# Cross-attention and mixture-of-experts kernel: block 1's transposed x in halves between quarters of the first weights, and a block's second statistics ahead of a unit's product

**Trace summary.** The page is one execution under the profiler, slowest core; times in us unless marked ns, Lnnn a source line. Parts: engine busy times, 40 slices in busy tenths (PEclk is TensorE's granted clock), DMA queues, the critical chain, the costliest instruction groups (busy, mean ns, idle before and its releaser), DMA issues.

```text
span 1059.2 us, 12225 instructions
## 1 busy us (share of the span) xinstructions
PE 1044.1 (99%) x4680; PEld 854.7 (81%) x4680; DVE 710.3 (67%) x1212; ACT 449.5 (42%) x653; POOL 50.4 (5%) x62
## 2 busy tenths in 40 slices
PE   7999999999999999999999999999999999999998
PEld 5787877877888888888888888788888888888887
DVE  7779687968484865848487684848556474838544
ACT  3763453564353343435344344525334442524430
POOL 2411121100000000000000000000000000000000
PEclk8999999999999999999999999999999999999999
DMA  9300104145141331514135446112021121112012
GB/s 319 131 25 26 80 21 159 59 120 159 59 136 44 100 100 60 159 60 138 41 100 179 150 128 231 48 40 80 20 80 41 60 60 60 41 40 76 24 41 80
DMA packets 88667, 94.73 MB, mean 89 GB/s; under 512 B 4384, under 2 KB 62880, under 8 KB 87712
## 3 DMA queue, kind: packets, MB, share of 16 engines
q1 hardware_dynamic: 87456, 90.73, 27.1%
q0 software_dynamic: 864, 3.15, 1.0%
q10 hardware_dynamic: 288, 0.07, 0.0%
HBM read 76.63 MB, written 17.30 MB: 89 GB/s over the span
## 4 chain that ended last, share of the span: by engine, by line
PE 87%; DVE 7%; ACT 2%; issue 2%; DMA 2%; POOL 0%; SPq 0%; DVEq 0%; POOLq 0%
PE gate_up L1593 15%; PE gate_up L1594 15%; PE gate_up L1595 15%; PE tiles L1480 10%; PE tiles L1482 10%; PE tiles L1481 10%; PE gate_up L1551 2%; PE gate_up L1552 2%; PE gate_up L1557 2%; PE tiles L1516 1%; DVE piece_lo L1163 1%; DMA wd_raw<-in_wd_dram 1%; DMA w_raw<-in_xT_dram 1%; DVE mids_lo L1241 1%; PE tiles L1508 1%
## 5 line engine op out<-in xcount | busy, mean ns | idle before, releaser
L1593 PE MATMUL gate_up<-xT_hi,piece_hi 128*128 128x512 f32 x448 | 174.8, 390 | 1.1 <-DVE mids L1202 0.6
L1480 PE MATMUL tiles<-wd_hi,mids_hi 128*128 128x512 f32 x448 | 174.4, 389 | 0.4 <-DVE mids_lo L1241 0.4
L1594 PE MATMUL gate_up<-xT_hi,piece_lo 128*128 128x512 f32 x448 | 174.3, 389 | 0.0
L1595 PE MATMUL gate_up<-xT_lo,piece_hi 128*128 128x512 f32 x448 | 174.3, 389 | 0.0
L1482 PE MATMUL tiles<-wd_hi,mids_lo 128*128 128x512 f32 x448 | 174.3, 389 | 0.0
L1481 PE MATMUL tiles<-wd_lo,mids_hi 128*128 128x512 f32 x448 | 174.3, 389 | 0.0
L1215 DVE SCALAR_TENSOR_TENSOR xacc<-tiles,rw,xacc 128x512 f32<-128x512 f32 x112 | 77.9, 750 | 137.3 <-PE tiles L1482 137.3
L1163 DVE TENSOR_TENSOR piece_lo<-piece,piece_hi 128x1024 fp32r<-128x1024 f32 x112 | 118.1, 1096 | 29.3 <-ACT piece_hi L797 28.1
L1593 PE MATMUL gate_up<-tx_hi,piece_hi 128*128 128x512 f32 x336 | 130.8, 389 | 0.5 <-DVE gates L1192 0.5
L1594 PE MATMUL gate_up<-tx_hi,piece_lo 128*128 128x512 f32 x336 | 130.8, 389 | 0.0
L1595 PE MATMUL gate_up<-tx_lo,piece_hi 128*128 128x512 f32 x336 | 130.7, 389 | 0.0
(11 more groups left out here) (175 smaller groups left out, 1411.1 us busy)
## 6 DMA issues: line engine op xcount, KB each, us to landing
piece<-in_wg_dram SPq DMA_DIRECT2D x40, 256.0 KB, 3.2
piece<-in_wu_dram SPq DMA_DIRECT2D x40, 256.0 KB, 3.3
wd_raw<-in_wd_dram SPq DMA_DIRECT2D x10, 1024.0 KB, 5.3
piece<-merged SPq DMA_DIRECT2D x32, 256.0 KB, 3.2
merged<-lora_w SPq DMA_DIRECT2D x6, 1024.0 KB, 4.2
x_back<-x_spill SPq DMA_DIRECT2D x9, 512.0 KB, 5.3
wd_raw<-merged SPq DMA_DIRECT2D x4, 1024.0 KB, 5.4
out_dram<-xacc SPq DMA_DIRECT2D x16, 256.0 KB, 4.1
```

Of the source, the lines that this page charges most:

```text
L1480: nc.tensor.matmul(dst, w_h, x_h, start=first, stop=False)
L1593: nc.tensor.matmul(dst, w_h, x_h, start=first and kt == 0, stop=False, skip_group_check=True)
L1594: nc.tensor.matmul(dst, w_l, x_h, start=False, stop=False, skip_group_check=True)
L1595: ins = nc.tensor.matmul(dst, w_h, x_l, start=False, stop=last and kt == 1, skip_group_check=True)
```

**Timings so far.**

| | before |
|---|---|
| median of 3 runs | 1060.62 us |
| profiled execution, its own time | 1060.91 us |
| its span | 1059.2 us |
| TensorE busy | 1044.1 us (99%) |
| VectorE busy | 710.3 us (67%) |
| ScalarE busy | 449.5 us (42%) |
| GpSimd busy | 50.4 us (5%) |
| TensorE busy, 10.0 to 22.5 us | 7.52 of 12.50 us |
| DMA share in the same stretch | 0.99 |
| TensorE busy, 60 to 80 us | 18.68 of 20.00 us |

**Task.**

```python
# layer 1, p = layernorm(x), per block
kv   = ctx @ W_k.T + b_k                      # 512 x 128
out  = p @ kv                                 # 512 x 128
sim  = (out @ kv.T) * 512 ** -0.5             # 512 x 512
sim  = (sim - mean) * rsqrt(var + 1e-6) * gamma + beta
x    = x + softmax(sim)
# layer 2, h = layernorm(x)
w    = router_weights(h, Wr, temperature)     # 512 x 8
gate, up = h @ Wg[e], h @ Wu[e]               # e < 2: + h @ Ga @ Gb, h @ Ua @ Ub
mid  = silu(gate) * up
o[e] = mid @ Wd[e]                            # e < 2: + mid @ Da @ Db
x    = x + sum_e w[e] * o[e]
```

**Change tried.** Block 1's transposed x is loaded in two halves of 256 columns. The first is issued after the first half of block 0's product with kv, the second after the second half. The first expert's gate and up weights are loaded in three portions (first quarter, second quarter, last two quarters) that stand between and behind these halves. ScalarE splits the first quarter of gate and of up each in an instruction of its own, around its copy of block 1's kv, and the second quarter right after the copy of kvT. Block 0's second half of transposed x is issued behind the second pair of x tiles. For block 1, VectorE takes the second statistics ahead of the mid product of unit 2, and GpSimd the reciprocal root and the shift ahead of that unit's low part.

```diff
-            load_xT0(0)
+            load_xT_half(0, 0)
             load_x0(PAIRS[0])
-            load_xT0(1)
             load_x0(PAIRS[1])
+            load_xT_half(0, 1)
...
             sp.wait_ge(kv_mm, 2)
             load_context(1)
-            for m, w in enumerate((wg, wu)):
-                sp.dma_start(first_raw(m), w[LORA_EXPERTS, :, :].rearrange("(k p) f -> p k f", p=P)).then_inc(gu_loaded, 16)
+            sp.wait_ge(out_mm, 1)
+            load_xT_half(1, 0)
+            load_first_gate_up(0, slice(0, P))
             sp.wait_ge(out_mm, 2)
-            load_xT(1)
+            load_xT_half(1, 1)
+            load_first_gate_up(1, slice(P, 2 * P))
+            load_first_gate_up(2, slice(2 * P, 4 * P))
...
+            def load_first_gate_up(i, cols):
+                for m, w in enumerate((wg, wu)):
+                    sp.dma_start(first_raw(m)[:, :, cols], w[LORA_EXPERTS, :, cols].rearrange("(k p) f -> p k f", p=P))\
+                      .then_inc(gu_loaded[i], 16)
...
             def first_low_part(m, f):          # GpSimd
                 cols = slice(f * P, (f + 1) * P)
-                pool.wait_ge(w_hi_made, f + 1)
+                if m == 0 and f == 0:
+                    pool.wait_ge(first_hi_made, 1)
+                else:
+                    pool.wait_ge(w_hi_made, f + 1)
...
                 low_part(n, 1, tokens)         # GpSimd, first_expert
-                low_part(n, 2, tokens)
-                inverse_root(n + 1, 2)
-                mean_shift(n + 3)
+                if tokens == SECOND:
+                    inverse_root(n + 1, 2)
+                    mean_shift(n + 3)
+                    low_part(n, 2, tokens)
+                else:
+                    low_part(n, 2, tokens)
+                    inverse_root(n + 1, 2)
+                    mean_shift(n + 3)
...
+            def split_first_quarter(m):        # ScalarE
+
+                act.wait_ge(gu_loaded[0], 32)
+                return nc.scalar.activation(w_hi[:, m, :, 0:P], first_raw(m)[:, :, 0:P], ACT.Copy)
...
             exps(0, PAIRS[0])
+            split_first_quarter(0).then_inc(first_hi_made, 1)
             copy_kv(1)
-            act.wait_ge(gu_loaded, 32)
-            split_gate_up(0, 0, first_raw)
+            split_first_quarter(1).then_inc(w_hi_made, 1)
             copy_kvT(1)
+            act.wait_ge(gu_loaded[1], 32)
+            split_gate_up(0, 1, first_raw)
             copy_outT(1, gate_up, (0,))
             for t in PAIRS[0]:
                 normalise(0, t, True, 1)
             copy_outT(1, gate_up, (1,))
             for t in PAIRS[0]:
                 x_high_part(0, t, tiles[:, SIM_BANK[t], :])
-            for f in (1, 2):
-                split_gate_up(0, f, first_raw)
+            act.wait_ge(gu_loaded[2], 32)
+            split_gate_up(0, 2, first_raw)
             exps(0, PAIRS[1])
...
                 add_attention(a)               # VectorE, first_expert
-                unit(n, 2, tokens)
-                ln2_stats(a)
+                if tokens == SECOND:
+                    ln2_stats(a)
+                    unit(n, 2, tokens)
+                else:
+                    unit(n, 2, tokens)
+                    ln2_stats(a)
...
             def x_times_kv(a, h, banks):       # TensorE
-                if a == 0:
-                    pe.wait_ge(xT0_loaded[h], 16)
+                if a < 2:
+                    pe.wait_ge(xT_half_loaded[h], 16 * a + 16)
                 else:
-                    pe.wait_ge(xT_loaded, 16 * a)
+                    pe.wait_ge(xT_loaded, 16 * (a - 1))
```

More of the change, by code:

```diff
@@ L211, in xattn_ffn_kernel @@
         xT_loaded = sem("xT_loaded")
-        xT0_loaded = [sem(f"xT0_loaded{h}") for h in range(2)]
+        xT_half_loaded = [sem(f"xT_half_loaded{h}") for h in range(2)]
         zeros_made = sem("zeros_made")
@@ L221, in xattn_ffn_kernel @@
         ctx_loaded = sem("ctx_loaded")
-        gu_loaded = sem("gu_loaded")
+        gu_loaded = [sem(f"gu_loaded{i}") for i in range(3)]
+        first_hi_made = sem("first_hi_made")
         d_loaded = sem("d_loaded")
@@ L409, in load_context, with load_xT_half @@
                 sp.dma_start(ctxT_sb, ctxT[a, :, :]).then_inc(ctx_loaded, 16)
-            def load_xT0(h):
+            def load_xT_half(a, h):
                 cols = slice(h * HALF, (h + 1) * HALF)
-                sp.dma_start(x_cols[:, :, cols], xT[0, :, cols].rearrange("(k p) i -> p k i", p=P)).then_inc(xT0_loaded[h], 16)
+                sp.dma_start(x_cols[:, :, cols], xT[a, :, cols].rearrange("(k p) i -> p k i", p=P)).then_inc(xT_half_loaded[h], 16)
+            def load_first_gate_up(i, cols):
+                for m, w in enumerate((wg, wu)):
+                    sp.dma_start(first_raw(m)[:, :, cols], w[LORA_EXPERTS, :, cols].rearrange("(k p) f -> p k f", p=P))\
+                      .then_inc(gu_loaded[i], 16)
             def load_x0(ts):
```

**Estimate beforehand.** TensorE, 99% busy, was taken to bound the kernel, so only its idle or low-clock time before 80 us could be won. The sum was 1060.6 - 3.2 - 0.3 = 1057.1 us, 8 times in 10 between 1055.7 and 1059.4.

**Effect.**

| | before | after |
|---|---|---|
| median of 4 runs | 1060.99 us (1059.91 to 1061.66) | 1055.84 us (1055.66 to 1056.02) |
| profiled execution, its own time | 1060.91 us | 1055.69 us |
| its span | 1059.2 us | 1054.0 us |
| TensorE busy | 1044.1 us | 1042.4 us |
| TensorE busy, 10.0 to 22.5 us | 7.52 us | 10.16 us |

By the medians the changed kernel is 5.15 us, or 0.49%, faster. The range held the time, 0.14 us from its low end.

A forecast was written before the change was run, and what follows sets the result against it.

The forecast's parts named there:

- The range: Whole kernel: 8 times in 10 between 1055.7 and 1059.4 us, likeliest 1057.1.
- The product with kv: Block 1's x times kv on TensorE: limited by ScalarE's copy of kv near 19.8 us, ending near 23.5 instead of 28.7.
- The cap on that gain: VectorE's residue of the transposed tiles, after block 1's product: start at 27.2 us at the earliest, so 2.6 us gained.
- the shift for the normalisation: Block 1, before ScalarE's normalisation: there only at 23.4 us, so the product's earlier end doesn't all come through.
- Up to 1.1 us more: VectorE's residue of the third quarter, 1.81 us while GpSimd subtracted: up to 1.1 us gained as GpSimd is done earlier.
- This term of the sum: Third unit, released by GpSimd at 37.69 us before: starts near 34 to 35, counted as 3.2 us.
- The statistics ahead of the unit's product: Second statistics come 0.42 us earlier; about 0.3 us of TensorE's 1.22 us wait goes.
- The way to the other side: Slow 512-byte rows hold ScalarE; first unit at clock 0.50, 3 us longer; 1060.8 us, or 1061.5 with a little more.
- the base: Time of the kernel before from which the prediction subtracted its terms: 1060.6 us.

**Why the prediction was nearly right, and what it mis-sized.**

The main cause of the 5.15 us is that TensorE's product of block 1's transposed x with kv came late and ran at half clock, so that VectorE, whose next work hangs on what stands behind that product, waited 2.56 us. Before the change TensorE stood idle for 3.85 us, waiting for block 1's transposed x, and then computed the product at a granted clock of 0.50 (1.2 GHz), in 6.30 us. After it the product starts 2.52 us earlier and takes 3.69 us at a clock of 1.00 (2.4 GHz), and VectorE's wait is gone. By the two traces that wait is the largest part of the 5.11 us by which TensorE starts on block 1's transposes earlier; 1.99 us more are three VectorE instructions that GpSimd's subtractions had held (1.13, 0.64 and 0.22), and 0.49 the reordered statistics.

The runs bear this out. Keeping TensorE busy with spare products during the wait, with nothing else changed, held the clock at 1.00 in 10 of 10 runs and brought 1.3 us by the medians (1060.06 to 1058.78). With the second quarter of the weights split early as well, which moves GpSimd's subtractions off VectorE's, it was 2.8 us (1060.08 to 1057.25), still with every transfer as before. Putting a wait of 3.44 us back into the changed kernel cost VectorE 0.32 us where the clock stayed up (1055.53 and 1055.70 us in all), and 1 to 3 us of the whole where it fell (1056.82 to 1058.47 us). By the lengths above, either the earlier start or the full clock alone would have taken away nearly all of VectorE's 2.56 us; this is an estimate, and no run has the early start with the fallen clock. Nor is it shown that the clock makes up most of the 5.15 us: it is a cost of its own, of 1.3 us by the one kernel that changed it alone. In runs of the unchanged kernel the time goes with the clock by up to 3.3 us (1057.71 us in 3 runs at 1.00, 1061.02 in 13 at 0.996 or 0.997), but a later transfer can be behind both. And 5.15 us is counted from four runs with a median of 1060.99; from 38 others (1060.06 and 1060.08 on two chips) it is 4.2 us.

The Trainium skill, "TensorE: Matmul & The Clock Gate", section "HAM oscillation — how this bites in real kernels", describes the same: a wait for a transfer lets the clock gate drop to half, and the work behind it starts cold. The traces agree, with 0.50 behind 3.85 us of idle time and 1.00 behind 1.21, but not each time: with the wait of 3.44 us put back, the profiled run kept 1.00.

Point by point:

- The product with kv was forecast to be limited by ScalarE's copy of kv near 19.8 us and to end near 23.5. It started at 19.90, behind that copy, and ended at 23.59. Right.
- The cap on that gain was put too low. The prediction held that VectorE could start its residue (the low part) of the transposed tiles at 27.2 us at the earliest, 2.6 us sooner than before. It started at 26.57, 3.26 us sooner. What it took for fixed was VectorE's own work ahead of it, but that held a wait of 0.64 us: the negated mean of 128x2 elements took 0.81 us under GpSimd's first subtraction, and takes 0.17 now that GpSimd starts that subtraction 1.03 us earlier. For the same reason the shift for the normalisation, forecast at 23.4 us, was there at 22.77. The prediction saw this effect in one place and missed it in the other.
- "Up to 1.1 us more" for the third quarter's subtraction beside GpSimd: 1.81 to 0.68 us, and 0.22 us more for a small one ahead of it (0.52 to 0.30). Right, and shown apart: with the second quarter split early and the loads as before, it took 0.69 us and the transposes of block 1 started 1.19 us earlier. But the prediction then counted 3.2 us for both terms, of up to 3.7. They came whole, and with the missed 0.64 and 0.22 us the third unit started 4.62 us earlier. This term of the sum, 3.2 us for 4.62, is the one that was mis-sized.
- The statistics ahead of the unit's product: 0.3 us forecast; TensorE's wait went from 1.22 to 0.56 us, and the transposes gained a further 0.49 us. Without that part the kernel took 1056.00 us, 0.16 more by the medians.
- The way to the other side (slow transfers of short rows hold ScalarE, and the clock falls behind several idle gaps, for 3 us in the first unit) didn't come about. The 512-byte rows, moved among others, did go slower (280 against 387 GB/s from 18 to 20 us), but the first quarter was there when ScalarE reached it at 18.66 us and the second at 20.75. With idle stretches of 1.21, 0.16 and 0.78 us the clock didn't fall. It can happen, though at a lower price: with the halves of x alone and whole weights, one profiled run had a clock of 0.52 behind idle stretches of 1.22, 0.93 and 0.78 us, and its first unit took 4.58 us against 3.24. The time given for this way, 1060.8 us, is also 0.7 us more than 1057.1 and the 3 us named, and what makes up the rest was not said.
- The clock of the product with kv stood in the forecast without a term of its own: an end at 23.5 us, from 19.8, is the product at full clock. That the clock is a cost apart from the wait, that it differs from run to run, and that the wait without it held VectorE for 0.32 us only, the prediction did not see. That the sum came near is in part luck of the base: it took a trace in which the clock had fallen, as it does in most runs by their means; in the 3 runs of 38 where it hadn't, 1.9 us were left to gain (1057.71 to 1055.84).

Not settled: with the spare products and the early split together, and no load changed, the kernel took 1057.25 us, against 1056.00 with all loads changed but the statistics as before. In the traces VectorE's residue starts 1.06 us later there (27.51 against 26.45), but 1.00 us of that is there already when VectorE reaches the negated mean (22.36 against 21.36), and 0.92 us of it stood idle for block 0's second pair of x tiles. The change issues that pair ahead of the second half of block 0's transposed x; the kernel before waited 0.59 us for it, the changed one not at all. So this part of the change can be worth something in some runs. It was not tried alone, and the trace with the 0.92 us is the slowest run of its kernel (1058.22 us).

**What to carry to other kernels.**

An idle stretch of the matrix engine has two prices, the wait and the clock behind it; find out which engine's chain ends last before the wait is believed, as here 3.44 us of waiting held VectorE for 0.32 us with the clock kept, and the kernel took 1 to 3 us more with the clock fallen. Spare products during the wait held the clock in 10 of 10 runs. Splitting a late transfer, so that no single wait is long, kept its mean at 1.00 in 8 of 10. When VectorE's short instructions over SBUF take several times their usual length, look at what GpSimd is doing, and move GpSimd's work to where it doesn't lengthen VectorE's. Here that was beside the residue of the transposed tiles, which has one input in PSUM: it took 1.28 us for two beside GpSimd's subtractions from 26.73 us on, and 1.29 beside none.

**What the runs showed of the hardware that was not expected.**

The same program falls into groups by its mean granted clock: 0.996 and 0.997 (1061.02 us), 0.998 (1059.71 us) and 1.000 (1057.71 us), in 13, 22 and 3 of 38 runs. In the profiled run, at 0.996, the clock was low behind the wait for the transfer, from about 21 to nearly 28 us; that the other runs differ in how long it was low there is inferred from their means. The changed kernel's four runs all have 1.000 and lie within 0.36 us; the kernel before spread over 1.75 us in its four, and over 4.6 us in 38. With only the statistics as before, five runs at 0.999 and 1.000 spread over 1.28 us, so how much of the spread the change takes away is open.

The clock also stayed up behind 3.44 us of idle TensorE in two runs of five, and in one trace (halves of x, whole weights) fell behind idle stretches of no more than 1.22 us.

A VectorE instruction of 128x2 elements was as long as 1.09 us (in the kernel with the second quarter split early) when it met a GpSimd subtraction, against 0.17 us in the four kernels in which it met none.
